# ELU in a graph-attention kernel written as min(exp − 1, relu): a relu in place in PSUM, one small VectorE instruction fewer a tile, GpSimd adding instead of subtracting

## The chip, the cores and the metric

One core of a Trainium2 chip runs the whole program. The metric is the device time of one execution in microseconds; the median of three executions stands for a kernel. The arithmetic is fp32, with every matmul operand split into a rounded part and its remainder.

## The reference

B = 8 batches of N = 1024 nodes with 256 features. Per batch:

```
h      = x W0                                     # 1024 x 256
s1, s2 = h a1, h a2
e      = leaky_relu(s1[:, None] + s2[None, :], 0.2) * adj
att    = softmax(e, axis=2)
x1     = layernorm(x + elu(att h + beta h))
out    = layernorm(x1 + norm_adj (x1 W1) + bias)   # norm_adj = D^-1/2 adj D^-1/2
```

Only elu concerns the change: elu(v) = v for v > 0 and exp(v) − 1 otherwise.

## The kernel before

The 64 row tiles (8 batches of 8 tiles of 128 rows) pass through one software pipeline. `steps` calls a `step` for every tile number n = 8b + t on each of four engines (TensorE, ScalarE, VectorE, GpSimd), and `last_step` from the last tile on; each engine's list is written out by hand, and semaphores tie the lists together. Nothing is scheduled by a planner, so an instruction that is late holds up all that stand behind it on its engine.

In step n:

- TensorE (`attend`, L1120) multiplies the unnormalized attention rows of tile n with h into the PSUM tile `bank_att`, in two halves of 12 matmuls of 256 columns; each half is followed by 6 matmuls of a filler (`make_h` for the batch after in steps t = 0 to 3, the product with W1 in steps t = 4 to 7). Then come eight transposes of tile n+1 into `bank_pt` (L1157) and eight matmuls that add tile n−2 into `bank_acc` (L1164). `attend` of the next tile waits for `elu_done` and for `pt_split`, the remainders of the transposed rows.
- ScalarE makes the exp of the softmax (L621) and rounds the transposed rows (`pt_hi`, L628). Its share of elu is two activations: exp(bank_att · inv_sum) into the SBUF tile `elu` (L692), then relu(1 − that) in place in `elu` (L695). L649 and L652 are the same two in the last steps. The normalization of the layernorm is L708, the rounded scaled tile L678, the broadcast of s1 + s2 L614, the rounding of the aggregate L578.
- VectorE does the leaky relu (L868), the mask and row maximum (L877), the statistics of the layernorms (L989, L993, L1002 to L1013), and the remainders `pt_lo` (L889), `h_lo` (L825) and `gt_lo` (L832). Its share of elu is `elu_of` (L898): min(bank_att · neg_inv, elu), which is −elu(v). `neg_inv` is −inv_sum, made by `negate_inv` (L862) for the next tile right behind `elu_of`.
- GpSimd does x − elu (L488), adds the bias (L494), scales and splits x1 (L452, L456), raises variances to −1/2 (L464 for outputs, L476 for x1, with L467, L470 and L478 behind them) and makes the remainder of the loaded transposed x (`rest_of_x`, L392, in steps t = 7, 0, 1, 2).

In n = 63 the subtraction x − elu stands on VectorE (L977).

Of the kernel before, what the change touches and what calls it, by code (L numbers as in the profile page):

```python
# [33 lines left out]
ALU = mybir.AluOpType  # L34
ACT = mybir.ActivationFunctionType
AXX = mybir.AxisListType.X

P = 128
B, N, D = 8, 1024, 256
# [10 lines left out]
SR = 3  # L50
# [3 lines left out]
def build(nc, x, xT, adj, adjT, W0, a, beta, W1, bias, out):  # L54
    s2_rows_d = nc.dram_tensor("s2_rows_d", (2, T, P), F32).ap()
    with ExitStack() as ctx:
        def sb(name, shape, dt=F32):
            return ctx.enter_context(nc.sbuf_tensor(name, shape, dt))
# [7 lines left out]
        def rings(columns):  # L66
            return [columns[:, i, :] for i in range(columns.shape[1])]
# [34 lines left out]

        elu = sb("elu", [P, D])

        (neg_inv, row_max, neg_max, row_sum, inv_sum, var_eps, rstd, mean_rstd, shift) = rings(
            sb("per_row", [P, 9, SR]))
        o_var_eps, o_rstd, o_mean_rstd, o_shift = rings(sb("o_per_row", [P, 4, 4]))
        moments = sb("moments", [P, 8 * SR + 16])
        stats, mv, o_stats, o_mv = (moments[:, i:i + r * w].rearrange("p (r w) -> p r w", r=r) for i, r, w in (
# [1 line left out]
        x1 = sb("x1", [P, XS, D])  # L111
# [15 lines left out]
        bank_att = pb("bank_att")  # L127
# [55 lines left out]
        def live(b, t, shift=0):  # L183

            return 0 <= T * b + t + shift < NT
# [191 lines left out]
        def _(pool):  # L377
# [64 lines left out]
            def step(b, half, u, t):  # L442
                n = b * T + t
                if live(b, t, -2):
                    k, s = (t - 2) % T, slot(u, t, -2)
                    wait(pool, x1s_used, n - 3)
                    if n in (2, 4, 6, 8):
                        pool.wait_ge(dis_ready, n // 2)
                    pool.wait_ge(x1_ready, n - 1)
                    if live(b, t, -1):  # L450
                        pool.wait_ge(r_done, n)
                    pool.tensor_tensor(elu[:, :], x1[:, s, :], dis[:, k:k + 1].to_broadcast([P, D]),  # L452
                                       ALU.mult).then_inc(x1s_done, 1)
                    pool.wait_ge(x1s_rounded, n - 1)
                    pool.wait_ge(x1s_done, n - 1)
                    pool.tensor_tensor(x1s_lo[:, t % 2, :], elu[:, :], x1s_hi[:, t % 2, :].bitcast(F32),  # L456
                                       ALU.subtract).then_inc(x1s_split, 1)
                if out_pair(b, t):
                    c, q = out_pair(b, t)
                    m = c * PAIRS + q + 1  # L460
                    two = slice(q % 2 * 2, q % 2 * 2 + 2)
                    pool.wait_ge(result_ready, m)
                    pool.wait_ge(ove_done, m)
                    pool.tensor_tensor(o_rstd[:, two], o_var_eps[:, two], neg_half[:, 0:2],  # L464
                                       ALU.pow).then_inc(orstd_done, 1)
                    pool.wait_ge(orstd_done, m)
                    pool.tensor_tensor(o_mean_rstd[:, two], o_mv[:, :, 0], o_rstd[:, two],  # L467
                                       ALU.mult).then_inc(omean_rstd_done, 1)
                    pool.wait_ge(omean_rstd_done, m + 1)
                    pool.tensor_tensor(o_shift[:, two], o_mean_rstd[:, two], neg_one[:, :],  # L470
                                       ALU.mult).then_inc(oshift_done, 1)
                if live(b, t, -1):
                    k = (n - 1) % SR
                    one = slice(k, k + 1)
                    pool.wait_ge(ve_done, n)
                    pool.tensor_tensor(rstd[:, one], var_eps[:, one], neg_half[:, 0:1], ALU.pow).then_inc(rstd_done, 1)  # L476
                    pool.wait_ge(rstd_done, n)
                    pool.tensor_scalar(shift[:, one], mv[:, k, 0:1], rstd[:, one], -1.0, ALU.mult,  # L478
                                       ALU.mult).then_inc(shift_done, 1)
                if makes_h(b, t) and t < 3:  # L480
                    rest_of_x(b + 1, t + 1)
                if makes_h(b + 1, 0) and t == 7:
                    rest_of_x(b + 2, 0)
                if live(b, t):
                    s = slot(u, t)
                    pool.wait_ge(x_in[s // 2], (half + 1) * 16)
                    pool.wait_ge(elu_done, n + 1)
                    pool.tensor_tensor(x1[:, s, :], x1[:, s, :], elu[:, :], ALU.subtract).then_inc(r_done, 1)  # L488
                if live(b, t, -2):
                    s = slot(u, t, -2)  # L490
                    if n == 2:
                        pool.wait_ge(bias_in, 16)
                    pool.wait_ge(x1s_split, n - 1)
                    pool.tensor_tensor(x1[:, s, :], x1[:, s, :], bias_bc[:, :], ALU.add).then_inc(x1b_done, 1)  # L494
                i = deg_group(n)
                if i is not None:
                    cols = slice(2 * i, 2 * i + 2)
                    pool.wait_ge(deg_clamped, i + 1)
                    pool.tensor_tensor(dis[:, cols], deg[:, cols], neg_half[:, 0:2], ALU.pow).then_inc(deg_rooted, 1)
                    pool.wait_ge(deg_rooted, i + 1)  # L500
                    pool.tensor_tensor(dis[:, cols], dis[:, cols], deg_pos[:, cols], ALU.mult).then_inc(dis_ready, 1)
                if n == -3:
                    rest_of_early_x(1, 0)
                    rest_of_adjT(1)
                if n == -1:
                    rest_of_adjT(2)
                    rest_of_adjT(3)
# [6 lines left out]
        def _(act):  # L514
# [116 lines left out]
            def last_step(b, half, u, t):  # L631

                n = b * T + t
# [10 lines left out]
                if live(b, t):  # L644
                    act.wait_ge(att_done, n + 1)
                    wait(act, r_done, n)
                    act.wait_ge(x1s_split, n - 2)
                    k = n % SR
                    nc.scalar.activation(elu[:, :], bank_att[:, 0:D], ACT.Exp,  # L649
                                         scale=inv_sum[:, k:k + 1]).then_inc(eu_done, 1)  # L650
                    act.wait_ge(eu_done, n + 1)
                    nc.scalar.activation(elu[:, :], elu[:, :], ACT.Relu, scale=-1.0,  # L652
                                         bias=ones[:, :]).then_inc(em_done, 1)
                if batch_live(b - 1) and t in (2, 3):
                    round_gt(b - 1, t - 2)
                if live(b, t, -1) and n < NT:
# [13 lines left out]
            def step(b, half, u, t):  # L670
                n = b * T + t
# [14 lines left out]
                if live(b, t):  # L686
                    act.wait_ge(att_done, n + 1)
                    wait(act, r_done, n)
                    if live(b, t, -2):
                        act.wait_ge(x1s_split, n - 1)  # L690
                    k = n % SR
                    nc.scalar.activation(elu[:, :], bank_att[:, 0:D], ACT.Exp,  # L692
                                         scale=inv_sum[:, k:k + 1]).then_inc(eu_done, 1)
                    act.wait_ge(eu_done, n + 1)
                    nc.scalar.activation(elu[:, :], elu[:, :], ACT.Relu, scale=-1.0,  # L695
                                         bias=ones[:, :]).then_inc(em_done, 1)
                if live(b, t, 1):
                    round_pt(n, 0)
                if makes_h(b, t):
# [47 lines left out]
        def _(dve):  # L747
# [107 lines left out]
                dve.scalar_tensor_tensor(out=part, in0=beta_ident[:, :], scalar=row_sum[:, k:k + 1], in1=part,  # L855
                                         op0=ALU.mult, op1=ALU.add).then_inc(prob_ready, 1)

            def negate_inv(m):

                k = m % SR  # L860
                dve.wait_ge(inv_done, m + 1)
                dve.tensor_scalar(neg_inv[:, k:k + 1], inv_sum[:, k:k + 1], -1.0, None, ALU.mult)  # L862

            def leaky_of(m):

                z = score[:, m % ZR, :]
# [26 lines left out]
            def elu_of(n):  # L893

                k = n % SR
                e = elu[:, :]
                dve.wait_ge(em_done, n + 1)
                dve.scalar_tensor_tensor(out=e, in0=bank_att[:, 0:D], scalar=neg_inv[:, k:k + 1],  # L898
                                         in1=e, op0=ALU.mult, op1=ALU.min).then_inc(elu_done, 1)

            def last_step(b, half, u, t):

# [62 lines left out]
                if live(b, t, -1):  # L965
                    k = (n - 1) % SR
                    dve.wait_ge(mv_done, n)
                    dve.tensor_scalar(var_eps[:, k:k + 1], mv[:, k, 1:2], EPS, None, ALU.add).then_inc(ve_done, 1)
                if live(b, t, 1):
                    negate_inv(n + 1)  # L970
                if live(b, t):
                    elu_of(n)
                if n == NT - 1:
                    s = slot(u, t)
                    dve.wait_ge(elu_done, n + 1)
                    dve.wait_ge(x_in[s // 2], (half + 1) * 16)
                    dve.tensor_tensor(x1[:, s, :], x1[:, s, :], elu[:, :], ALU.subtract).then_inc(r_done, 1)  # L977

            def step(b, half, u, t):
                n = b * T + t  # L980
# [48 lines left out]
                    mask_and_max(n + 2)  # L1029
                if live(b, t):  # L1030
                    elu_of(n)
                if live(b, t, 1):
                    negate_inv(n + 1)
                if live(b, t, 2):
                    negate_max(n + 2)
                if live(b, t, 1):
# [272 lines left out]
```

## Time and profile before

| what | value |
|---|---|
| median of 3 runs | 512.26 us (512.08 to 513.85) |
| the profiled execution's own time | 511.57 us |
| its span, first to last instruction | 509.8 us |
| TensorE matmul busy | 472.0 us, 93% |
| VectorE busy | 467.7 us, 92% |
| ScalarE busy | 414.7 us, 81% |
| GpSimd busy | 384.5 us, 75% |
| mean granted TensorE clock | 0.986 |

Busy shares are averages over the span; which engine holds up the others has to be read stretch by stretch. Where an instruction's start is less than the duration of the one before it behind that one's start, the two overlap: the time that an instruction takes from its engine is then the distance between two starts, not its duration. The chain that ended last is the list of waits followed back from the last instruction; its shares add up to the span.

### The profile page before, as it was taken

The page shows a single profiled execution, that of the slowest core. Times are in us where ns is not written, and L with a number is a line of the kernel's source. Part 1 is how long each engine was busy: PE and PEld are TensorE (multiplying, and loading weights), DVE is VectorE, ACT ScalarE, POOL GpSimd, SP SyncE. Part 2 cuts the span into 40 slices and gives each one's busy share as a digit, 9 for nine tenths or more (in the row PEclk, how much of TensorE's full clock was granted, in tenths as well). Part 3 has the DMA queues.
Part 4 walks back from the last instruction along what each step waited for, and adds up shares of the span by engine and source line. Part 5 has one row for each costly group of instructions (what it writes and reads, how often), then busy time and mean ns, then how long its engine had stood idle before and what let it go on. Part 6 is the DMA issues. An engine that isn't in the chain of part 4 may idle for free.

```text
span 509.8 us, 10359 instructions
## 1 busy us (share of the span) xinstructions
PE 472.0 (93%) x3358; PEld 435.1 (85%) x3358; DVE 467.7 (92%) x1228; ACT 414.7 (81%) x833; POOL 384.5 (75%) x523
## 2 busy tenths in 40 slices
PE   5866889999999999999999999999999999899983
PEld 4755778999998999989998899989998899889963
DVE  5999998999998999999998999999999999999766
ACT  4869987898888978898789978898789978997743
POOL 4554867986789868996789767997789767876643
PEclk9959999999999999999999999999999999999998
DMA  8774222011222221311132212311232011300102
GB/s 283 268 255 81 82 77 83 24 41 22 77 90 84 43 57 50 123 44 23 63 105 83 43 42 64 105 62 22 64 105 84 0 43 64 104 1 2 42 22 103
DMA packets 25049, 38.61 MB, mean 76 GB/s; under 512 B 9377, under 2 KB 9505, under 8 KB 24994
## 3 DMA queue, kind: packets, MB, share of 16 engines
q1 hardware_dynamic: 24994, 37.92, 23.9%
q8 instruction: 29, 0.48, 0.4%
q14 instruction: 26, 0.21, 0.2%
HBM read 29.49 MB, written 8.42 MB: 74 GB/s over the span
## 4 chain that ended last, share of the span: by engine, by line
PE 56%; DVE 19%; POOL 10%; ACT 7%; issue 5%; DMA 2%; SPq 0%; POOLq 0%; ACTq 0%; DVEq 0%
PE bank_att L1120 24%; PE bank_acc L1164 13%; PE bank_mix L1120 9%; PE bank_pt L1157 7%; DVE pt_lo L889 3%; PE bank_pt L1120 2%; DVE score L868 2%; DVE score L877 2%; POOL xs_lo L392 2%; ACT pt_hi L628 2%; POOL elu L452 2%; DMA xT_sb<-xT_d 2%; DVE x L843 2%; POOL x1s_lo L456 1%; POOL o_per_row L464 1%
## 5 line engine op out<-in xcount | busy, mean ns | idle before, releaser
L1120 PE MATMUL bank_att<-h_hi,pt_hi 128*128 128x256 f32 x512 | 147.0, 287 | 9.7 <-DVE pt_lo L889 6.2
L1120 PE MATMUL bank_att<-h_hi,pt_lo 128*128 128x256 f32 x512 | 145.2, 284 | 0.0
L1120 PE MATMUL bank_att<-h_lo,pt_hi 128*128 128x256 f32 x512 | 145.2, 284 | 0.0
L1120 PEld LDWEIGHTS bank_att<-h_hi,pt_hi 128*128 128x128 f32 x512 | 97.4, 190 | 20.3 <-DVE elu L898 8.9
L1120 PEld LDWEIGHTS bank_att<-h_lo,pt_hi 128*128 128x128 f32 x512 | 97.5, 190 | 1.7
L1120 PEld LDWEIGHTS bank_att<-h_hi,pt_lo 128*128 128x128 f32 x512 | 97.6, 191 | 0.0
L868 DVE SCALAR_TENSOR_TENSOR score<-score 128x1024 f32<-128x1024 f32 x64 | 84.7, 1323 | 1.7 <-ACT score L614 1.6
L889 DVE TENSOR_TENSOR pt_lo<-bank_pt,pt_hi 128x512 fp32r<-128x512 f32 x128 | 82.3, 681 | 3.5 <-ACT pt_hi L628 0.8
L456 POOL TENSOR_TENSOR x1s_lo<-elu,x1s_hi 128x256 fp32r<-128x256 f32 x61 | 63.4, 1039 | 23.6 <-ACT x1s_hi L678 18.8
L1157 PE MATMUL bank_pt<-ident,score 128*128 128x128 f32 x512 | 68.6, 276 | 11.6 <-DVE score L855 11.3
L628 ACT ACTIVATE pt_hi<-bank_pt 128x512 fp32r<-128x512 f32 x128 | 72.3, 596 | 7.4 <-PE bank_pt L1157 2.8
L1164 PE MATMUL bank_acc<-adjT_hi,x1s_hi 128*128 128x512 f32 x256 | 77.0, 416 | 1.2 <-DVE x1s_lo L922 0.7
L877 DVE CUSTOM_DVE_ANT_0 score<-score,adj_sb 128x1024 f32<-128x1024 f32 x64 | 77.7, 1214 | 0.1
L692 ACT ACTIVATE elu<-bank_att,per_row 128x256 f32<-128x256 f32 x63 | 29.9, 474 | 58.7 <-PE bank_att L1120 43.4
L614 ACT ACTIVATE score<-s2b,s 128x1024 f32<-128x1024 f32 x64 | 73.8, 1154 | 0.0
L621 ACT ACTIVATE score<-score,per_row 128x1024 f32<-128x1024 f32 x64 | 73.6, 1151 | 0.0
L1164 PE MATMUL bank_acc<-adjT_hi,x1s_lo 128*128 128x512 f32 x256 | 71.4, 395 | 0.0
L1157 PEld LDWEIGHTS bank_pt<-ident,score 128*128 128x128 f32 x512 | 57.6, 141 | 14.3 <-DVE score L855 12.9
L488 POOL TENSOR_TENSOR x<-x,elu 128x256 f32<-128x256 f32 x63 | 46.6, 740 | 28.6 <-DVE elu L898 28.6
L452 POOL TENSOR_TENSOR elu<-x,dis 128x256 f32<-128x256 f32 x61 | 61.6, 1010 | 3.9 <-ACT x L708 2.3
L1164 PEld LDWEIGHTS bank_acc<-adjT_hi,x1s_lo 128*128 128x128 f32 x256 | 48.0, 187 | 11.8
L1164 PEld LDWEIGHTS bank_acc<-adjT_hi,x1s_hi 128*128 128x128 f32 x256 | 43.3, 189 | 7.9 <-DVE x1s_lo L922 1.1
(177 smaller groups left out, 1124.7 us busy)
## 6 DMA issues: line engine op xcount, KB each, us to landing
x<-x_d SPq DMA_DIRECT2D x32, 256.0 KB, 2.8
out_d<-x SPq DMA_DIRECT2D x32, 256.0 KB, 2.0
xT_sb<-xT_d SPq DMA_DIRECT2D x26, 256.0 KB, 2.7
adj_sb<-adj_d SPq DMA_DIRECT2D x8, 512.0 KB, 5.7
adj_sb<-adjT_d SPq DMA_DIRECT2D x7, 512.0 KB, 7.3
s2b<-s_rows_d SPq DMA_DIRECT2D x7, 512.0 KB, 4.3
x<-xT_d SPq DMA_DIRECT2D x6, 256.0 KB, 4.5
x<-adjT_d SPq DMA_DIRECT2D x1, 512.0 KB, 10.5
```

Source lines behind the costliest of these rows:

```text
L452: pool.tensor_tensor(elu[:, :], x1[:, s, :], dis[:, k:k + 1].to_broadcast([P, D]), ALU.mult).then_inc(x1s_done, 1)
L456: pool.tensor_tensor(x1s_lo[:, t % 2, :], elu[:, :], x1s_hi[:, t % 2, :].bitcast(F32), ALU.subtract).then_inc(x1s_split, 1)
L488: pool.tensor_tensor(x1[:, s, :], x1[:, s, :], elu[:, :], ALU.subtract).then_inc(r_done, 1)
L614: nc.scalar.activation(score[:, m % ZR, :], s2b[:, :], ACT.Identity, bias=s12[:, m // T % 2, m % T, 0:1]).then_inc(z_ready, 1)
L621: nc.scalar.activation(z, z, ACT.Exp, bias=neg_max[:, k:k + 1], accum_out=row_sum[:, k:k + 1]).then_inc(exp_done, 1)
L628: nc.scalar.activation(pt_hi[:, 4 * i:4 * i + 4, :], bank_pt[i][:, :].rearrange("p (k q) -> p k q", k=4), ACT.Copy).then_inc(pt_rounded, 1)
L868: dve.scalar_tensor_tensor(out=z, in0=z, scalar=SLOPE, in1=z, op0=ALU.mult, op1=ALU.max).then_inc(leaky_done, 1)
L877: dve.tensor_tensor_reduce(out=z, in0=z, in1=adj_sb[:, m % T, :], scale=1.0, scalar=-3.4e38, op0=ALU.mult, op1=ALU.max, accum_out=row_max[ ...
L889: dve.tensor_tensor(pt_lo[:, 4 * i:4 * i + 4, :], bank_pt[i][:, :].rearrange("p (k q) -> p k q", k=4), pt_hi[:, 4 * i:4 * i + 4, :].bitcas ...
L1120: mm = pe.matmul(bank, lhs[l](p), rhs[r](p), start=first and j == 0, stop=last and j == len(passes) - 1, skip_group_check=skip)
L1157: mm = pe.transpose(bank_pt[i][:, j * P:(j + 1) * P], score[:, (n + 1) % ZR, k * P:(k + 1) * P], ident[:, :])
L1164: mm = pe.matmul(bank_acc[2 * i + c][:, :], l[:, par, c * P:(c + 1) * P], r[:, k, i * HALF:(i + 1) * HALF], start=first and k == 0, stop=l ...
```

## The change

ScalarE's second activation reads `bank_att` instead of `elu`, and writes relu(bank_att · inv_sum) back into `bank_att`; its bias operand `ones` goes, and a per-row scale operand comes. `elu_of` on VectorE becomes min(elu − 1, bank_att), with the immediate −1 in place of the per-row operand `neg_inv`, and its tensor in PSUM is now the second input. `negate_inv` and its 64 instructions go. The result is +elu(v), so x + elu is an addition, on GpSimd and once on VectorE. All waits and semaphores stay where they were.

```diff
-                    nc.scalar.activation(elu[:, :], elu[:, :], ACT.Relu, scale=-1.0,
-                                         bias=ones[:, :]).then_inc(em_done, 1)
+                    nc.scalar.activation(bank_att[:, 0:D], bank_att[:, 0:D], ACT.Relu,
+                                         scale=inv_sum[:, k:k + 1]).then_inc(em_done, 1)
...
-            def negate_inv(m):
-
-                k = m % SR
-                dve.wait_ge(inv_done, m + 1)
-                dve.tensor_scalar(neg_inv[:, k:k + 1], inv_sum[:, k:k + 1], -1.0, None, ALU.mult)
-
...
-                dve.scalar_tensor_tensor(out=e, in0=bank_att[:, 0:D], scalar=neg_inv[:, k:k + 1],
-                                         in1=e, op0=ALU.mult, op1=ALU.min).then_inc(elu_done, 1)
+                dve.scalar_tensor_tensor(out=e, in0=e, scalar=-1.0, in1=bank_att[:, 0:D], op0=ALU.add,
+                                         op1=ALU.min).then_inc(elu_done, 1)
...
-                if live(b, t, 1):
-                    negate_inv(n + 1)
...
-                    pool.tensor_tensor(x1[:, s, :], x1[:, s, :], elu[:, :], ALU.subtract).then_inc(r_done, 1)
+                    pool.tensor_tensor(x1[:, s, :], x1[:, s, :], elu[:, :], ALU.add).then_inc(r_done, 1)
```

## Rows read from the trace of the kernel before

**Rows 1.** The page's chain that ended last: shares by engine.

```profile
PE 56%; DVE 19%; POOL 10%; ACT 7%; issue 5%; DMA 2%; SPq 0%; POOLq 0%; ACTq 0%; DVEq 0%
```

**Rows 2.** Stretches between two VectorE elu: length, then busy us of PE, PEld, DVE, ACT, POOL.

```profile
209.84:217.50 7.66, 7.57 (x55) 6.85 (x54) 6.54 (x17) 6.65 (x16) 7.24 (x11) 1.00 0.42 124
217.50:225.18 7.68, 7.18 (x53) 6.34 (x52) 7.49 (x21) 7.65 (x20) 6.89 (x9) 1.00 0.09 35
238.45:245.47 7.02, 7.02 (x54) 6.65 (x53) 6.77 (x20) 5.12 (x9) 4.09 (x6) 1.00 0.21 75
```

**Rows 3.** The chain that ended last, 200 to 219 us: start, us, what.

```profile
200.40 0.81 POOL o_per_row L464
...
212.34 0.71 POOL x L488
213.04 0.02 issue
213.06 0.43 DVE moments L993
...
217.58 0.40 DVE elu L898
217.98 0.06 DVE per_row L862
218.04 0.06 DVE per_row L884
218.10 0.61 DVE pt_lo L889
218.71 0.14 issue
218.84 1.66 PE bank_att L1120 x12
```

**Rows 4.** TensorE's longest wait in one batch, from the timeline of 217 to 219 us.

```profile
218.84 0.36 PE L1120 MATMUL bank_att<-h_hi,pt_hi 128*128 128x256 f32 x1 [0.38 <-DVE pt_lo L889]
```

**Rows 5.** VectorE's timeline from 225 us: start, duration, line, tiles.

```profile
225.18 0.48 DVE L898 SCALAR_TENSOR_TENSOR elu<-bank_att,per_row,elu 128x256 f32<-128x256 f32 x1
225.58 0.14 DVE L862 TENSOR_SCALAR per_row<-per_row 128x1 f32<-128x1 f32 x1
225.64 0.14 DVE L884 TENSOR_SCALAR per_row<-per_row 128x1 f32<-128x1 f32 x1
...
226.89 0.41 DVE L825 TENSOR_TENSOR h_lo<-bank_mix,h_hi 128x256 fp32r<-128x256 f32 x1
227.22 0.42 DVE L993 BATCH_NORM_STATS2 moments<-x 128x6 f32<-128x256 f32 x1
```

**Rows 6.** Groups of ScalarE and GpSimd instructions by line: busy us, mean ns, idle before.

```profile
L614 ACT ACTIVATE score<-s2b,s 128x1024 f32<-128x1024 f32 x64 | 73.8, 1154 | 0.0
L494 POOL TENSOR_TENSOR x<-x,bias_bc 128x256 f32<-128x256 f32 x61 | 45.0, 738 | 0.0
L695 ACT ACTIVATE elu<-elu,small 128x256 f32<-128x256 f32 x63 | 32.1, 510 | 2.1
L678 ACT ACTIVATE x1s_hi<-x,dis 128x256 fp32r<-128x256 f32 x61 | 30.9, 507 | 0.1
L692 ACT ACTIVATE elu<-bank_att,per_row 128x256 f32<-128x256 f32 x63 | 29.9, 474 | 58.7 <-PE bank_att L1120 43.4 <-POOL x1s_lo L456 15.2
```

**Rows 7.** The chain again: first and last of nine VectorE elu, and ScalarE's relu in the drain.

```profile
38.83 0.48 DVE elu L898
39.31 0.06 DVE per_row L862
...
459.18 0.40 DVE elu L898
459.57 0.06 DVE per_row L862
...
485.81 0.51 ACT elu L652
```

**Rows 8.** ScalarE's timeline from 221 us: the two roundings of the aggregate.

```profile
221.53 1.09 ACT L578 ACTIVATE gt_hi<-bank_acc 128x512 fp32r<-128x512 f32 x2
```

More of the change, by code:

```diff
@@ L103, in build @@
         elu = sb("elu", [P, D])
-        (neg_inv, row_max, neg_max, row_sum, inv_sum, var_eps, rstd, mean_rstd, shift) = rings(
-            sb("per_row", [P, 9, SR]))
+        (row_max, neg_max, row_sum, inv_sum, var_eps, rstd, mean_rstd, shift) = rings(
+            sb("per_row", [P, 8, SR]))
         o_var_eps, o_rstd, o_mean_rstd, o_shift = rings(sb("o_per_row", [P, 4, 4]))
@@ L694, in step @@
                     act.wait_ge(eu_done, n + 1)
-                    nc.scalar.activation(elu[:, :], elu[:, :], ACT.Relu, scale=-1.0,
-                                         bias=ones[:, :]).then_inc(em_done, 1)
+                    nc.scalar.activation(bank_att[:, 0:D], bank_att[:, 0:D], ACT.Relu,
+                                         scale=inv_sum[:, k:k + 1]).then_inc(em_done, 1)
                 if live(b, t, 1):
@@ L976, in last_step @@
                     dve.wait_ge(x_in[s // 2], (half + 1) * 16)
-                    dve.tensor_tensor(x1[:, s, :], x1[:, s, :], elu[:, :], ALU.subtract).then_inc(r_done, 1)
+                    dve.tensor_tensor(x1[:, s, :], x1[:, s, :], elu[:, :], ALU.add).then_inc(r_done, 1)
             def step(b, half, u, t):
@@ L1031, in step @@
                     elu_of(n)
-                if live(b, t, 1):
-                    negate_inv(n + 1)
                 if live(b, t, 2):
```

## The prediction

> **What bounds the kernel now.** I read first the shares of the chain that ended last, then the stretches between two tiles, and then the chain piece by piece. The chain [rows 1] lies on TensorE for 56%, on VectorE for 19%, on GpSimd for 10% and on ScalarE for 7%. So TensorE is the bound over most of the span, but not everywhere. The stretches show where [rows 2]: a step of the second half of a batch takes 7.02 us, and TensorE is busy for 7.02 of them; nothing that another engine saves can shorten such a step. A step of the first half takes 7.66 or 7.68 us, in which TensorE is busy for 7.57 and 7.18, while VectorE, ScalarE and GpSimd do the extra work of the batch after (splitting x and h) and of the batch before (rounding the aggregate). Only these steps, the filling of the pipeline and its drain can repay a shorter elu.
>
> The chain says what holds up those steps [rows 3]. From 200.40 to 213.04 us it runs down GpSimd without leaving it for an elu: power, scaling, remainder of x, the sum of x and elu. Over these 12.6 us a quicker elu is worth nothing, since GpSimd reaches L488 late by its own work. Then VectorE takes over at 213.06 and keeps the chain until 218.71. In that piece stand one elu (0.40 us), one `negate_inv` (0.06 us) and the negation of the maximum, and at its end TensorE has waited 0.38 us for `pt_lo` [rows 4]. This is the one stall in each batch that the change can shorten, and 0.38 us is the most that can be had there.
>
> **The change, part by part.** *The removed `negate_inv`, 64 instructions on VectorE.* Each has a duration of 0.14 us, but its start and that of the instruction behind it are 0.06 us apart [rows 5], and the chain too charges it 0.06 [rows 3]. I take 0.06 us. The Trainium skill says otherwise ("VectorE: DVE Perf Modes", section "The DRAIN you can't avoid"): the next instruction does not start before the pipeline has emptied, by which the whole 0.14 us would come back. By the rule nine places on the chain would repay 0.7 us more than my sum has; here the negation of the maximum starts at 225.64, while L862 from 225.58 lasts 0.14 us, so this trace does not agree.
>
> *`elu_of` on VectorE.* Before, 0.40 us lie between its start and the next [rows 5]: a tensor from PSUM, one from SBUF and a per-row operand. The new form has the same two tensors in exchanged places and an immediate. The nearest row is L825, which also takes one tensor from PSUM and one from SBUF, 256 columns, and no per-row operand: 226.89 to 227.22, or 0.33 us. So I take a gain of 0.07 us. No row has its PSUM tensor as the second input. The ends are 0.07 us gained, and nothing gained if the exchanged inputs or the two operations in one cost what the per-row operand did.
>
> *The relu on ScalarE.* Before, 510 ns from SBUF to SBUF with one per-row operand. From SBUF with a per-row scale there is L678, 507 ns; from PSUM with a per-row scale there is L692, 474 ns [rows 6]. The new relu has the operands of L692 and differs only in that it writes to PSUM, which no instruction of ScalarE in this trace does. I take 0.474, a gain of 0.035 us. The other end is a conflict of reading and writing in one bank, at half the rate: 1024 columns cost 1154 ns and 256 cost 507 [rows 6], so a column costs (1154 − 507)/768 = 0.84 ns, and 256 columns at half rate cost 0.22 us more: 0.69 us, a loss of 0.18. The Trainium skill ("PSUM — Partial Sum Buffer", section "Specifications (TRN2)") calls ScalarE faster to PSUM than to SBUF; no run here shows it yet, and my sum takes nothing from it. The wait for `eu_done` between the two activations stays, so the relu is not started earlier.
>
> *GpSimd's addition.* L494 is an addition of the same shape and takes 738 ns [rows 6]; I set the difference from the subtraction to zero. VectorE's one addition in the drain likewise.
>
> *No wait is added or moved.* `bank_att` is read and written by ScalarE until the relu is done, but TensorE's next `attend` waited for `elu_done` before as well, and that comes after both. What becomes late next, where VectorE is quicker: in the step behind the stall ScalarE is busy for 7.65 of 7.68 us [rows 2], and VectorE needs its rounded aggregate from 221.53 us on [rows 8]. So VectorE's gain is cut there to what ScalarE gains, and does not pile up from step to step.
>
> **The sum.** On the chain the pair of elu and `negate_inv` stands nine times (the first and the last are shown) [rows 7]: in two steps of the filling (38.83 and 59.30), once in each of five batches (from 160.03 on; 217.58 is shown), and twice towards the end (453.05, 459.18). 9 × (0.07 + 0.06) = 1.17 us. ScalarE's relu stands on the chain at six places, the last at 485.81 [rows 7]: 6 × 0.035 = 0.21 us. Together 1.4 us. The other 55 elu of VectorE and 57 relu of ScalarE lie beside TensorE, or beside GpSimd's stretch, and are set to nothing; if TensorE's cover were gone each VectorE pair would count 0.13 us. The profiled execution took 511.57 us, which gives 510.2; the median of the runs is 0.69 us above it, so the forecast is 512.26 − 1.4 = 510.9 us, 0.27% less. A measurement of this kernel can tell about 0.5% from no change, 2.6 us: under 509.7 would be faster and over 514.8 slower. With nothing gained from VectorE's new form it would be 9 × 0.06 + 0.21 = 0.75 us, and 511.5.
>
> **The rivals.** *VectorE gates the whole first half of a batch.* The chain shows one path only; another nearly as late could be on VectorE in all four long steps. VectorE is busy for 7.49 of 7.68 us in one of them [rows 2]. Then 4 × 0.13 us would come back in each of six batches, 3.1 us, with 0.7 us from the other four of the nine places and the relu: 3.8 us, 508.5. Against it stands GpSimd's 12.6 us on the chain [rows 3], and VectorE's 6.54 us of work in the step before. 15%.
>
> *The gain is covered.* The 0.38 us stall is one of several partners that arrive together; with VectorE early, ScalarE or GpSimd is late instead by the same amount, at the stall and in the filling. Then only the drain's relu and scatter are left, some 0.1 us: 512.2. For it speaks that all four engines are busy for 85% or more in the long steps [rows 2]. 20%.
>
> *The relu in PSUM is slow, and the kernel slower.* The place is L695 and L652 in the changed form; the price is 0.18 us each, as worked out above. It counts at the six places on the chain and twice in each of six batches in the steps in which ScalarE is full [rows 2]: 18 × 0.18 = 3.2 us, less VectorE's 1.2 us: 2.0 us more, 514.3. It decides from about 0.07 us a relu on, where 18 of them eat up VectorE's gain. If VectorE's form with PSUM second is dearer too, it passes 514.8. Nothing in the trace speaks for a conflict; only the lack of a row for such a write leaves it open. 10%.
>
> **How the numbers follow.** The forecast has 55%, the three rivals 15, 20 and 10. Faster by over 0.5% takes the first rival and a little of the forecast's scatter, 17%. Slower takes half of the third, 5%. The rest, 78%, lies within 0.5%. The range is 508.8 to 513.0 us: it holds the forecast, its ends and the covered case, and leaves out most of the first rival and of the third.
>
> **What would show it.** Right: the changed relu has a mean of 0.47 us; the next start behind VectorE's elu comes after 0.33 us; the 64 negations are gone and VectorE's busy time is about 64 × 0.14 + 64 × 0.07 = 13 us less; TensorE's wait for `pt_lo` in the second step of a batch is 0.1 us shorter, and the steps of the second half still take 7.02 us. Wrong: a relu over 0.58 us, or steps of the first half that shrink by more than 0.1 us each, which would give VectorE's time back in full; or a wait of VectorE for ScalarE that grows by what `pt_lo`'s wait loses.

## The result, and the profile after

The changed kernel took 510.92 us (median of 15 runs, 509.58 to 512.52) against 512.26 us before (15 runs, 511.29 to 514.7): the ratio is 0.9973, with a 95% interval of 0.9961 to 0.9985. That is 1.3 us less in the medians, 0.27% by the ratio, within the 0.5% that one comparison tells from no change, though its interval leaves out 1. The profiled execution took 511.28 us.

The page of the changed kernel, busy times and shares of the chain. Here L1110 is `attend`, L892 `elu_of`, L883 `pt_lo` and L878 the negation of the maximum.

```profile
PE 472.7 (93%) x3358; PEld 435.5 (85%) x3358; DVE 462.2 (91%) x1164; ACT 411.7 (81%) x833; POOL 384.0 (75%) x523
...
PE 53%; DVE 16%; POOL 12%; ACT 9%; issue 6%; DMA 2%; SPq 1%; POOLq 0%; ACTq 0%; DVEq 0%
```

VectorE has 64 instructions fewer, but its busy time fell by only 5.5 us, from 467.7. The stretches between two VectorE elu, as in [rows 2]:

```profile
210.36:218.05 7.69, 7.69 (x55) 6.87 (x54) 6.50 (x16) 6.62 (x16) 7.27 (x11) 1.00 0.42 133
218.05:225.69 7.64, 7.16 (x53) 6.31 (x52) 7.44 (x18) 7.61 (x20) 6.89 (x9) 1.00 0.12 38
238.79:245.78 6.99, 6.99 (x55) 6.64 (x53) 6.64 (x19) 5.06 (x9) 4.14 (x6) 1.00 0.20 74
```

The first long one did not shrink (7.66 before), the second shrank by 0.04 us. The step bound by TensorE went from 7.02 to 6.99 us, which no edited instruction explains.

VectorE's timeline, answering to [rows 5]:

```profile
225.69 0.42 DVE L892 SCALAR_TENSOR_TENSOR elu<-elu,bank_att 128x256 f32<-128x256 f32 x1
226.03 0.15 DVE L878 TENSOR_SCALAR per_row<-per_row 128x1 f32<-128x1 f32 x1
226.09 1.28 DVE L883 TENSOR_TENSOR pt_lo<-bank_pt,pt_hi 128x512 fp32r<-128x512 f32 x2
```

From the start of elu to that of `pt_lo` it is now 0.40 us; it was 0.52 (225.18 to 225.70). The groups by line, answering to [rows 6]:

```profile
L692 ACT ACTIVATE elu<-bank_att,per_row 128x256 f32<-128x256 f32 x63 | 29.9, 475 | 58.5 <-PE bank_att L1110 38.3 <-POOL x1s_lo L456 20.2
L695 ACT ACTIVATE bank_att<-bank_att,per_row 128x256 f32<-128x256 f32 x63 | 28.2, 448 | 2.0
L892 DVE SCALAR_TENSOR_TENSOR elu<-elu,bank_att 128x256 f32<-128x256 f32 x64 | 26.5, 415 | 9.0 <-ACT bank_att L695 6.5 <-ACT bank_att L652 2.1
```

The relu in place in PSUM takes 448 ns, less than the 474 forecast from L692: there is no conflict in the bank. The total waits:

```profile
DVE pt_lo L883 <- ACT pt_hi L628: 6.9, 25, 0.5
DVE elu L892 <- ACT bank_att L695: 6.5, 9, 2.1
PE bank_att L1110 <- DVE pt_lo L883: 4.7, 8, 1.1
```

VectorE now waits 6.9 us, 25 times, for ScalarE's `pt_hi`; before it was 0.8 us, 3 times. Where it waits matters: 24 of the 25 waits, 6.8 us, lie in steps t = 4 to 7, which TensorE bounds. VectorE's longest wait in total from 233 to 262 us, the steps t = 4 to 7 of one batch:

```profile
DVE pt_lo L883 <- ACT pt_hi L628: 0.8, 3, 0.3
```

In the four steps ahead of them (203 to 233 us) there is no such wait. TensorE's wait for `pt_lo` fell from 6.2 to 4.7 us. In the second step of this batch it is 0.29 us; before it was 0.38 [rows 4]:

```profile
219.27 0.36 PE L1110 MATMUL bank_att<-h_hi,pt_hi 128*128 128x256 f32 x1 [0.29 <-DVE pt_lo L883]
```

The best ruler is the distance between the first matmuls of two `attend`, since it leaves out the filling, in which profiles of one kernel differ (tile 1 begins at 40.75 and at 40.09 us in the two of the changed kernel). For the batch from tile 32 on, from the matmuls' starts in the traces (us, to about 0.01; t0-1 is the step from the tile with t = 0 to the one with t = 1; "dose" and the like are the experiments below):

```
                        t0-1 t1-2 t2-3 t3-4 t4-5 t5-6 t6-7 t7-0   batch
before                  7.28 7.67 7.67 7.11 7.01 7.00 7.01 7.01   57.76
changed                 7.18 7.69 7.66 7.12 6.98 7.00 6.99 6.99   57.61
changed, again          7.18 7.67 7.65 7.12 6.98 7.00 6.99 6.99   57.58
before, no negation     7.20 7.68 7.68 7.13 7.01 7.00 7.01 7.01   57.72
changed, negation back  7.22 7.69 7.65 7.11 7.03 7.01 7.01 7.00   57.72
changed, pointer        7.25 7.67 7.64 7.11 6.98 7.00 6.99 6.99   57.63
dose at t = 0           7.39 7.44 7.66 7.13 7.02 7.02 7.02 7.02   57.70
dose at t = 1           7.17 7.92 7.40 7.12 7.02 7.02 7.02 7.02   57.69
dose at t = 2           7.15 7.69 7.89 7.12 7.02 7.02 7.02 7.02   57.93
dose at t = 4 to 7      7.15 7.68 7.65 7.11 7.02 7.02 7.02 7.02   57.67
relu in two             7.21 7.68 7.76 7.11 7.01 6.99 6.99 7.00   57.75
changed, old addresses  7.18 7.67 7.65 7.11 7.01 7.00 7.01 7.01   57.64
before, new addresses   7.31 7.65 7.69 7.12 6.98 7.00 6.99 6.99   57.73
relu in other columns   7.18 7.67 7.51 7.11 6.99 6.99 6.99 7.00   57.44
```

In up to two of the six full batches VectorE waits in t1-2 for the DMA of the next transposed x (0.67 us at 158.46 in the kernel before), and the step takes 7.84 to 8.60 us. Every kernel but "changed, pointer" has such a late landing, before and changed alike. Over the six batches from tile 8 to 56 the distance went from 345.80 us to 344.86 and 344.64 in the two profiles of the changed kernel, 0.9 to 1.2 us less. From tile 56 to 63 it went from 46.52 to 46.22. From tile 1 to 8, in the filling, it grew, from 49.05 to 49.49 and 49.45. But that stretch reads 48.8 to 50.3 in the profiles of the experiments, with no order by edit: it is scatter, and what the edit gains there stays open. The two profiled executions differ by only 0.3 us for this reason. In the drain, the time from the last `attend` to the end of the span went from 28.23 to 28.18 us, about what the shorter relu on its chain gives.

### The profile page after: what moved, and what is told of

It is laid out like the page before. It is cut to its first block, busy times and chain, and to the rows that moved or that the text cites. A ratio compares the mean times of both kernels' runs of the same rounds, so it can differ in the third digit from the quotient of the medians.

```text
span 509.5 us, 10295 instructions
## 1 busy us (share of the span) xinstructions
PE 472.7 (93%) x3358; PEld 435.5 (85%) x3358; DVE 462.2 (91%) x1164; ACT 411.7 (81%) x833; POOL 384.0 (75%) x523
## 4 chain that ended last, share of the span: by engine, by line
PE 53%; DVE 16%; POOL 12%; ACT 9%; issue 6%; DMA 2%; SPq 1%; POOLq 0%; ACTq 0%; DVEq 0%
PE bank_att L1110 22%; PE bank_acc L1154 13%; PE bank_mix L1110 8%; PE bank_pt L1147 7%; POOL elu L452 3%; DVE pt_lo L883 2%; ACT pt_hi L628 2%; POOL xs_lo L392 2%; DMA xT_sb<-xT_d 2%; PE bank_pt L1110 2%; DVE x L843 2%; POOL x1s_lo L456 2%; POOL o_per_row L464 1%; DVE score L862 1%; ACT score L621 1%
## 5 line engine op out<-in xcount | busy, mean ns | idle before, releaser
L1110 PE MATMUL bank_att<-h_hi,pt_hi 128*128 128x256 f32 x512 | 147.0, 287 | 7.3 <-DVE pt_lo L883 4.7
L1110 PE MATMUL bank_att<-h_hi,pt_lo 128*128 128x256 f32 x512 | 145.5, 284 | 0.0
L1110 PE MATMUL bank_att<-h_lo,pt_hi 128*128 128x256 f32 x512 | 145.3, 284 | 0.0
L1110 PEld LDWEIGHTS bank_att<-h_hi,pt_hi 128*128 128x128 f32 x512 | 97.4, 190 | 17.4 <-issue 7.7
L1110 PEld LDWEIGHTS bank_att<-h_lo,pt_hi 128*128 128x128 f32 x512 | 97.5, 190 | 1.7
L1110 PEld LDWEIGHTS bank_att<-h_hi,pt_lo 128*128 128x128 f32 x512 | 97.6, 191 | 0.0
L883 DVE TENSOR_TENSOR pt_lo<-bank_pt,pt_hi 128x512 fp32r<-128x512 f32 x128 | 83.2, 683 | 7.7 <-ACT pt_hi L628 6.9
L862 DVE SCALAR_TENSOR_TENSOR score<-score 128x1024 f32<-128x1024 f32 x64 | 85.7, 1339 | 1.8 <-ACT score L614 1.6
L1147 PE MATMUL bank_pt<-ident,score 128*128 128x128 f32 x512 | 69.8, 279 | 11.2 <-DVE score L855 10.3
L692 ACT ACTIVATE elu<-bank_att,per_row 128x256 f32<-128x256 f32 x63 | 29.9, 475 | 58.5 <-PE bank_att L1110 38.3
```

The lines of the kernel that those rows point to most:

```text
L862: dve.scalar_tensor_tensor(out=z, in0=z, scalar=SLOPE, in1=z, op0=ALU.mult, op1=ALU.max).then_inc(leaky_done, 1)
L883: dve.tensor_tensor(pt_lo[:, 4 * i:4 * i + 4, :], bank_pt[i][:, :].rearrange("p (k q) -> p k q", k=4), pt_hi[:, 4 * i:4 * i + 4, :].bitcas ...
L1110: mm = pe.matmul(bank, lhs[l](p), rhs[r](p), start=first and j == 0, stop=last and j == len(passes) - 1, skip_group_check=skip)
L1147: mm = pe.transpose(bank_pt[i][:, j * P:(j + 1) * P], score[:, (n + 1) % ZR, k * P:(k + 1) * P], ident[:, :])
```

## The experiments

Each was timed in five rounds beside the kernel before.

**The changed kernel again**, as the companion of the next three.

> The changed kernel as it is, beside the three others, so that each is compared with it on one chip. By the prediction's sum 1.4 us less than the kernel before, a ratio of 0.997.

Measured: 510.35 us against 512.55, ratio 0.996 (0.9945 to 0.9974).

**The negation alone, out of the kernel before.**

```diff
-                if live(b, t, 1):
-                    negate_inv(n + 1)
...
+                dve.wait_ge(inv_done, n + 1)
                 dve.wait_ge(em_done, n + 1)
-                dve.scalar_tensor_tensor(out=e, in0=bank_att[:, 0:D], scalar=neg_inv[:, k:k + 1],
+                dve.scalar_tensor_tensor(out=e, in0=bank_att[:, 0:D], scalar=inv_sum[:, k:k + 1],
```

> The kernel before with the 64 negations left out and inv_sum read in place of neg_inv, so elu's positive side has the wrong sign; all else is as before. My theory (0.06 us each, nine places on the chain): 0.5 us less, ratio 0.999. If the pipeline had to empty behind each (0.14 us at nine places): 1.3 us less, 0.9975. If VectorE gated four steps of each batch (28 places of 0.06): 1.7 us less, 0.9967. If the gain is covered by ScalarE: no change.

Measured: 512.03 us, ratio 0.9993 (0.998 to 1.0006). The interval leaves out the 0.9975 of full durations and the 0.9967 of four gated steps a batch, and can't tell 0.5 us from nothing. The trace can: t0-1 is 0.08 us shorter, and the batch 0.04 us; over the six batches it is 0.21 us (345.59). So a negation is worth about 0.04 us a batch by this pair of traces.

**The negation put back into the changed kernel.**

```diff
+                if live(b, t, 1):
+                    negate_inv(n + 1)
```

> The changed kernel with the 64 negations put back behind elu_of, read by nobody. My theory: 0.5 us more than the changed kernel, ratio to before 0.998. Full durations on the path: 1.3 us more, 1.000. Covered: the changed kernel's own time, 0.997.

Measured: 512.1 us, ratio 0.9992 (0.9971 to 1.0012), too wide to decide. Since `per_row` is again as long as before, its partner is the changed kernel with the old addresses, below: t0-1 is 0.04 us longer and the batch 0.08 us (57.72 against 57.64). The mirror image has the same sign; between them a negation is worth 0.04 to 0.08 us a batch.

**The per-row operand put back.**

```diff
-                dve.scalar_tensor_tensor(out=e, in0=e, scalar=-1.0, in1=bank_att[:, 0:D], op0=ALU.add,
+                dve.scalar_tensor_tensor(out=e, in0=e, scalar=neg_one[:, 0:1], in1=bank_att[:, 0:D], op0=ALU.add,
```

> The changed kernel with the immediate -1 of elu_of replaced by a per-row operand that holds -1. My theory: elu_of goes back from 0.34 to 0.40 us between starts, nine places, 0.6 us more than the changed kernel, ratio 0.998. If it was not the per-row operand that cost the 0.07 us but the tensor from PSUM standing first: the mean stays at 415 ns and the time is the changed kernel's.

Its group by line:

```profile
L892 DVE SCALAR_TENSOR_TENSOR elu<-elu,small,bank_att 128x256 f32<-128x256 f32 x64 | 30.4, 476 | 9.0 <-ACT bank_att L695 6.4 <-ACT bank_att L652 2.1
```

476 ns against 415, and 479 before: it is the per-row operand that costs 0.06 us, and the tensor in PSUM costs the same in either place. Measured: 511.47 us, ratio 0.9976 (0.9963 to 0.9988), which cannot tell the expected 0.998 from the changed kernel's 0.996. In the trace t0-1 goes back by 0.07 us (7.25), and the batch by 0.02 or 0.05, against the two profiles of the changed kernel.

**Doses of VectorE's time**, the map of where it counts. Four one-column instructions behind `elu_of` take 0.24 us, here in the second dose (L900 is elu, L864 the four):

```profile
217.98 0.41 DVE L900 SCALAR_TENSOR_TENSOR elu<-elu,bank_att 128x256 f32<-128x256 f32 x1
218.31 0.32 DVE L864 TENSOR_SCALAR extra<-per_row 128x1 f32<-128x1 f32 x4
218.55 0.14 DVE L886 TENSOR_SCALAR per_row<-per_row 128x1 f32<-128x1 f32 x1
```

```diff
+            def extra_of(m):
+
+                k = m % SR
+                dve.wait_ge(inv_done, m + 1)
+                for i in range(4):
+                    dve.tensor_scalar(extra[:, i, k:k + 1], inv_sum[:, k:k + 1], -1.0, None, ALU.mult)
...
+                if live(b, t, 1) and t == 0:
+                    extra_of(n + 1)
```

> The changed kernel with four extra one-column instructions (0.24 us together) on VectorE behind elu_of in the first step of each batch (t = 0). My theory: GpSimd's stretch of 12.6 us covers them, time of the changed kernel, ratio 0.997. If VectorE gates the whole first half: 0.24 us in each of eight batches, 1.9 us more, ratio 1.001.

Measured: 512.24 us, ratio 0.9993 (0.9977 to 1.0009), between the two. The trace decides: the next attend is late by 0.21 us (7.39), and the one behind it early by as much (7.44 for 7.67). Nothing is left at the end of the batch. What covers it is argued from GpSimd's stretch: at t = 1 ScalarE's exp, and all that stands behind it on ScalarE, waits for GpSimd's `x1s_lo`, not for VectorE. In the changed kernel:

```profile
216.82 0.47 ACT L692 ACTIVATE elu<-bank_att,per_row 128x256 f32<-128x256 f32 x1 [1.04 <-POOL x1s_lo L456]
```

With `t == 1` in its place:

> The same four instructions in the second step of each batch (t = 1), where the chain runs over VectorE's elu. My theory: 0.24 us in at least six of eight batches, 1.5 to 1.9 us more than the changed kernel, ratio 1.000 to 1.001. If the gain is covered there by ScalarE: nothing, 0.997.

Measured: 511.39 us, ratio 0.9977 (0.9959 to 0.9995). My theory fell: the step takes the whole dose (7.92), but the next gives all of it back (7.40 for 7.65), and the batch is as long as with the dose at t = 0. The stall that the chain shows at t = 1 holds up nothing in the end.

With `t >= 4`:

> The same four instructions in the last four steps of each batch (t = 4 to 7), 31 steps and 7.4 us of VectorE's time in all. My theory: TensorE bounds these steps, 0 to 0.5 us more, ratio 0.997 to 0.998. If VectorE's time counted wherever it is 90% busy: up to 7.4 us more, 1.012.

Measured: 511.63 us, ratio 0.9978 (0.9967 to 0.999). 7.4 us more of VectorE's time in these steps are worth nothing; the rival's 1.012 is out. The steps take 7.02 us, but they do so too in the other doses, which have nothing there. This was the first sign that something other than instructions sets the 0.02 us.

With `t == 2`, run after these:

> The changed kernel with four extra one-column instructions (0.24 us together) on VectorE behind elu_of in the third step of each batch (t = 2). New theory (ScalarE's list gates VectorE in this step, and VectorE's list from the aggregate's remainder to the next pt_lo gates TensorE after it, with no step behind in which it is made up): the interval between the second-half attends t = 2 to 3 goes from 7.65 to about 7.85 us and the step after it does not get shorter by as much; 0.1 to 0.2 us a batch. Rival (everything in the first half is made up, as it was at t = 0 and t = 1): the batch stays at its time.

Measured: 513.32 us, ratio 1.0014 (0.9996 to 1.0033), the only dose clearly above the changed kernel. t2-3 is 7.89, the step behind stays at 7.12, and the batch is 57.93 against 57.67 to 57.70 for the other doses: the whole 0.24 us stays. This is where VectorE's elu counts. That this step has no slack because ScalarE's list gates VectorE ahead of it is borne out by the relu in two, next. The chain that ended last in the changed kernel shows this gate in one batch, from ScalarE's exp and relu at t = 1 to the rounded aggregate that VectorE's remainder `gt_lo` waits for:

```profile
273.58 0.75 POOL x1s_lo L456
...
274.44 0.48 ACT elu L692
...
274.94 0.02 ACT bank_att L695
...
279.78 0.50 ACT gt_hi L578
280.28 0.02 issue
280.30 0.86 DVE gt_lo L832 x2
```

**ScalarE's relu in two halves.**

```diff
-                    nc.scalar.activation(bank_att[:, 0:D], bank_att[:, 0:D], ACT.Relu,
-                                         scale=inv_sum[:, k:k + 1]).then_inc(em_done, 1)
+                    nc.scalar.activation(bank_att[:, 0:P], bank_att[:, 0:P], ACT.Relu,
+                                         scale=inv_sum[:, k:k + 1])
+                    nc.scalar.activation(bank_att[:, P:D], bank_att[:, P:D], ACT.Relu,
+                                         scale=inv_sum[:, k:k + 1]).then_inc(em_done, 1)
```

> The changed kernel with the relu in two instructions of 128 columns, some 0.2 us more of ScalarE's time in each step, the dose that the slow rival (a relu of 0.69 us) put on it. The rival's count of 18 places gives 3.6 us more than the changed kernel, ratio 1.004; the chain's six places alone give 1.2 us more, 0.9995; if ScalarE is never on the path, 0.997.

ScalarE's timeline in it:

```profile
216.73 0.34 ACT L697 ACTIVATE bank_att<-bank_att,per_row 128x128 f32<-128x128 f32 x1
217.00 0.33 ACT L699 ACTIVATE bank_att<-bank_att,per_row 128x128 f32<-128x128 f32 x1
217.25 0.60 ACT L628 ACTIVATE pt_hi<-bank_pt 128x512 fp32r<-128x512 f32 x1
```

The pair takes 0.52 us to the next start, 0.15 more than the relu whole (223.96 to 224.33 below), not 0.2. Measured: 512.11 us, ratio 0.9992 (0.9977 to 1.0008), nearer the six places than the eighteen. In the trace t2-3 is 7.76 for 7.65, and the batch 0.14 to 0.17 us longer: ScalarE's list is on the path into the fourth attend, with t1-2 unchanged. So time on ScalarE's relu is paid once in every full batch, not only at the chain's six places.

**The addresses.** `per_row` is shorter by one group of columns, so every tensor behind it moved. First the changed kernel with the unused group kept:

```diff
-        (row_max, neg_max, row_sum, inv_sum, var_eps, rstd, mean_rstd, shift) = rings(
-            sb("per_row", [P, 8, SR]))
+        (unused, row_max, neg_max, row_sum, inv_sum, var_eps, rstd, mean_rstd, shift) = rings(
+            sb("per_row", [P, 9, SR]))
```

> The changed kernel with the unused column group kept in per_row, so that every tensor behind it has its old address; no instruction differs. New theory (part of the gain is from addresses: steps bound by TensorE take 6.99 us with the new ones and 7.01 with the old): those steps go back to 7.01 us, 0.02 us each in some 40 steps, 0.7 us more than the changed kernel, ratio 0.998. Rival (the addresses do nothing, and TensorE's steps differ by which instructions the other engines run beside them): 6.99 us and 0.997.

Then the kernel before with `neg_inv` taken out of `per_row` and put behind all other tensors:

```diff
+        neg_inv = sb("neg_inv", [P, SR])
```

> The kernel before with neg_inv moved behind all other tensors, so that these have the changed kernel's addresses; no instruction differs from before. New theory: steps bound by TensorE take 6.99 us, 0.7 us less than before, ratio 0.9986. Rival: 7.01 us and 1.000.

TensorE's timelines, first matmuls of two attends in a step that TensorE bounds. The kernel before:

```profile
247.67 0.28 PE L1120 MATMUL bank_att<-h_hi,pt_hi 128*128 128x256 f32 x1
254.68 0.28 PE L1120 MATMUL bank_att<-h_hi,pt_hi 128*128 128x256 f32 x1
```

The kernel before with the new addresses:

```profile
248.91 0.28 PE L1121 MATMUL bank_att<-h_hi,pt_hi 128*128 128x256 f32 x1
255.91 0.28 PE L1121 MATMUL bank_att<-h_hi,pt_hi 128*128 128x256 f32 x1
```

The changed kernel with the old addresses:

```profile
249.37 0.28 PE L1110 MATMUL bank_att<-h_hi,pt_hi 128*128 128x256 f32 x1
256.38 0.28 PE L1110 MATMUL bank_att<-h_hi,pt_hi 128*128 128x256 f32 x1
```

7.01, 7.00 and 7.01 us. Over the 24 such steps of the six full batches the means are 7.009 us before, 6.995 with the new addresses, 6.992 in the changed kernel, and 7.010 in the changed kernel with the old ones. So the address does it, and the instructions don't. But it is worth less than I expected. Old addresses: 511.49 us, ratio 0.9978 (0.9958 to 0.9998); the batch is 0.03 to 0.06 us longer. New addresses in the kernel before: 512.69 us, ratio 0.9987 (0.9969 to 1.0004); the batch is 0.03 us shorter, since t0-1, where TensorE waits for VectorE, gives half back (7.31 for 7.28). Both intervals hold the expected ratio, and a much smaller effect too; the 0.7 us are not borne out, the traces show 0.2 to 0.3 us over the six batches.

**The relu in other columns of the bank.** Exp and relu no longer touch the same data, so ScalarE need not wait between them.

```diff
-                    act.wait_ge(eu_done, n + 1)
-                    nc.scalar.activation(bank_att[:, 0:D], bank_att[:, 0:D], ACT.Relu,
+                    nc.scalar.activation(bank_att[:, D:2 * D], bank_att[:, 0:D], ACT.Relu,
...
+                dve.wait_ge(eu_done, n + 1)
                 dve.wait_ge(em_done, n + 1)
-                dve.scalar_tensor_tensor(out=e, in0=e, scalar=-1.0, in1=bank_att[:, 0:D], op0=ALU.add,
+                dve.scalar_tensor_tensor(out=e, in0=e, scalar=-1.0, in1=bank_att[:, D:2 * D], op0=ALU.add,
```

> The changed kernel with the relu written to columns 256 to 511 of the same PSUM bank, and so without the wait for the exp; VectorE waits for both. The wait of about 0.15 us between the two activations goes from ScalarE's list in every step. Theory (ScalarE's list gates the third and fourth step of a batch, as the relu in two showed): 0.1 us less at t = 2 to 3 in each of six batches and 0.1 us at the six places on the chain, 1.2 us less than the changed kernel, ratio 0.995. Rival (GpSimd's stretch bounds all of it): the changed kernel's time, 0.997.

ScalarE's timeline at t = 2 in the changed kernel:

```profile
223.45 0.47 ACT L692 ACTIVATE elu<-bank_att,per_row 128x256 f32<-128x256 f32 x1
223.96 0.45 ACT L695 ACTIVATE bank_att<-bank_att,per_row 128x256 f32<-128x256 f32 x1
224.33 0.59 ACT L628 ACTIVATE pt_hi<-bank_pt 128x512 fp32r<-128x512 f32 x1
```

And in this one (its L691 and L693):

```profile
221.07 0.47 ACT L691 ACTIVATE elu<-bank_att,per_row 128x256 f32<-128x256 f32 x1
221.44 0.44 ACT L693 ACTIVATE bank_att<-bank_att,per_row 128x256 f32<-128x256 f32 x1
```

From exp to relu it is 0.37 us instead of 0.51. Measured: 510.12 us against 512.71, ratio 0.9946 (0.9927 to 0.9964), the fastest of all. t2-3 is 7.51 for 7.65 and the batch 57.44 for 57.58, as expected; the distance over six batches is 344.70 us, no less than the changed kernel's 344.64, because two of them had the late landing (8.32 and 8.19). It beats the kernel before; that it beats the changed kernel (0.996, 0.9945 to 0.9974) is likely from the regular batches, but not shown by the times.

A relu in an SBUF tile of its own was not tried.

## Why the prediction was right, and where it was not

**The time.** 510.9 us forecast, 510.92 measured. The interval of the ratio holds anything from 0.8 to 2.0 us less, so the time alone bears out no term of the sum. The sum's parts met it less well than its total: what was forecast 0.13 us in each of five batches is 0.12 to 0.13 us in each of six with the addresses kept (57.76 to 57.64), plus some 0.05 from the addresses, which the prediction did not have. The 0.2 to 0.3 us of the addresses stand where the sum had 0.26 us for two places in the filling that no trace could show. That the total came out to 0.1 us is partly luck.

**The negation, 0.06 us.** Right: 0.06 between starts; out of the kernel before it brought 0.04 us a batch, put back it cost 0.08. The Trainium skill's rule that the next instruction waits until the pipeline is empty ("VectorE: DVE Perf Modes", section "The DRAIN you can't avoid") would have made it 0.14; the timed ratio 0.9993 (0.998 to 1.0006) and the starts of the four extra instructions, 0.24 us in all, do not agree. The prediction took only half of that section: it also says that an instruction that is not held back by its rule on the one ahead starts earlier, and with that the 0.06 us agree.

**`elu_of`, 0.07 us.** Right, with 0.06 (0.34 between starts for 0.40), and for the reason given: the pointer put back restored 476 ns.

**The relu, 0.035 us and no conflict.** The duration came out better, 448 ns for 474, so it is 0.06 us shorter than before. From its start to the next one on ScalarE, at t = 0 and 1, it went from 0.42 to 0.37 us. The slow rival is out. But the sum gave the relu six places on the chain and set it to nothing in the other batches, while the relu in two and the relu in other columns show that its time counts once in each full batch. Put back alone it was not: of the 0.13 us a batch, the negation has 0.04 to 0.08 and the per-row operand 0.02 to 0.05, so what is left for the relu, 0 to 0.07 us, is not shown.

**The place where it counts: wrong.** This is the step of the prediction that failed. It put the gain in each batch at the stall of t = 1, "the one stall in each batch that the change can shorten". That wait did shrink, from 0.38 to 0.29 us, but the dose at t = 1 showed that the next step makes good any delay there. The one place where VectorE's elu is paid in full is t = 2, whose elu is not on the chain that the profile traced. The prediction had the reason in its hand, that ScalarE is full in that step and gates VectorE behind it, and yet counted the place before it. The table shows how the three steps hang together. Summed from t = 0 on, the changed kernel's attends come 0.10 us earlier at t = 1, 0.08 or 0.10 at t = 2, 0.09 or 0.12 at t = 3, in its two profiles. In every trace these three attends start 0.15 us after the end of `pt_lo`, so each is earlier by what VectorE gained in its own step, and what is gained at t = 1 or 2 is not handed on, as the doses there were not; only what t = 3 has is kept. The one behind it, at t = 4, starts over 0.3 us after `pt_lo`: there TensorE bounds. TensorE's own spacing tells the same. From the matmul ahead of `attend` to `attend` it is 0.23 us at t = 4, where nothing is waited for; at t = 3 it was 0.49 us and is 0.37 now. So 0.12 of some 0.26 us that TensorE waited there came back. About one elu and one negation are paid a batch either way: the place was wrong and the size nearly right, with the relu's share in it not told apart.

**The rivals.** VectorE gating all four long steps: out, as doses at t = 0 and 1 left nothing. The covered gain: right for t1-2 alone, where nothing came back; t = 2 and the last batch (0.30 us from tile 56 to 63) did pay. The sign named for it, a longer wait of VectorE for ScalarE, came (0.8 to 6.9 us) and misleads: it grew by 6.1 us where `pt_lo`'s wait lost 1.5, and it lies in steps t = 4 to 7, which have nothing to give.

**The busy time, "13 us less": wrong, 5.5 us.** I added durations, and overlapped instructions do not add: by starts it is 64 × 0.12 = 7.7 us. Of the rest, the leaky relu's group grew from 84.7 to 85.7 us and that of `pt_lo` from 82.3 to 83.2, for a reason not tested.

**Steps of 7.02 us unchanged: wrong by 0.02,** from the addresses.

**Open.** What the two places in the filling gained is below its scatter of over a microsecond. What the relu brings by itself was not measured.

## What to carry to other kernels

A stall on the chain that ended last is not yet a place where time can be had: where several engines are nearly full, a dose of a known length in one step of the loop at a time shows in one trace whether the following step makes it good. Cost small vector instructions by the distance of starts, and a per-row operand as an instruction of its own. A wait that grows says nothing until its place is known. And when an edit shortens a buffer, keep its length in one control, since moved addresses alone can look like part of the gain.

## What was not expected of the hardware

TensorE's steps took 6.99 or 7.01 us by where tensors in SBUF lie, with the same instructions: taking 12 bytes a partition out of `per_row`, and so moving all that lies behind it, made means of 6.995 for 7.009 us, and with 48 bytes more behind `per_row` (the doses) it was 7.02. All 14 profiles fall into these three groups by their addresses. What in an address matters was not found. A ScalarE activation from PSUM to PSUM took 448 ns where the same shape from PSUM to SBUF took 475; that ScalarE is faster to PSUM than to SBUF, as the Trainium skill says ("PSUM — Partial Sum Buffer", section "Specifications (TRN2)"), agrees, though the two instructions differ in function too (relu and exp).
